# Gated attention and feed-forward block: GpSimd's additions in another order, PSUM operands for VectorE, other homes for row sums

## The edit

In the feed-forward chunks GpSimd does its addition L799 ahead of the two second parts of the chunk before, no longer behind them; L801 stays behind them. In the chunks VectorE's sum L1323 is written to its PSUM bank in place, L1326 reads it there, and the second SiLU (L988) writes bank 7, which L1330 reads. The down projections' scaling is done in PSUM in place, in banks 0 and 1, and TensorE waits for both operations of a tile before its bank is used again. ScalarE normalises the duo's rows into PSUM too (four activations instead of two), and VectorE's four row sums each take one operand from there. The softmax's row sums move from bank 4 into the scores' own banks, and the scores of tile i wait for the inverses of tile i - 2 instead of its shifted scores. VectorE makes four of the fourteen sums of weights (two of s1, two of s2) that GpSimd made, and GpSimd's others come up to one tile later. A SiLU is run once ahead of the chunks. The row sums of duo 1 stand after results 0, 1, 3 and 4 instead of ahead of result 0 and after 0, 1 and 3.

```diff
...
 
         warm_ps = psum[:, 2048:2560]
-        row_sum = psum[:, 2048:2048 + 2 * H].rearrange("p (m h) -> p m h", m=2)
+        row_sum = psum[:, 0:2 * HL].rearrange("p (m n) -> p m n", m=2)[:, :, 0:H]
 
...
 
         def down_ps(i):
-            return bank(7 - i % 2)
+            return bank(i % 2)
 
         def last_ps(n):
 
-            return (bank(0), down_ps(DUO - 1))[n]
+            return (bank(2), down_ps(DUO - 1))[n]
+
+        silu2_ps = bank(7)
+        b12_ps = psum[:, 2048 + HALF:2048 + 2 * HALF]
+        below_ps = psum[:, 2560:2560 + 2 * HALF]
 
 
         worst = part_max[0:1, 0:4]
 
 
         names = ["g_up", "exp_scale", "v_up", "v_down", "tanh_x", "tanh_f",
-                 "attn_gain", "t0", "t1", "h_bound", "h_up", "gate_k", "up_k", "down_k"]
+                 "attn_gain", "t0", "t1", "h_bound", "h_up", "gate_k", "up_k", "down_k", "t_silu"]
 
...
                     sum_of_weights(s1_parts[0:3], ALU.add)
                 elif t == 10:
-                    pool.wait_ge(piece_cast, 2 * PPW)
-                    sum_of_weights(s1_parts[3:], ALU.add)
-                    pool.wait_ge(weight_sums, S1_STEPS)
-                    sum_of_weights(s2_parts[0:1], ALU.subtract)
-                elif t == 11:
-                    sum_of_weights(s2_parts[1:3], ALU.subtract)
+                    pool.wait_ge(piece_cast, PPW + 5)
+                    sum_of_weights(s1_parts[3:4], ALU.add)
                 elif t == 12:
+                    pool.wait_ge(weight_sums, 4)
+                    pool.wait_ge(s1_rest, 2)
+                    sum_of_weights(s2_parts[2:3], ALU.subtract)
+                elif t == 13:
                     sum_of_weights(s2_parts[3:], ALU.subtract)
-                elif t == 13:
+                elif t == 14:
                     sum_of_weights(s3_parts[0:1], ALU.subtract)
-                elif t == 14:
+                elif t == 15:
                     sum_of_weights(s3_parts[1:], ALU.subtract)
...
                 for j in range(JCH):
                     n = p * JCH + j
-                    if j:
-                        second_parts_of_hidden(n - 1)
                     pool.wait_ge(u2_ready, n + 1)
                     pool.wait_ge(p5_copied_again, n + 1)
                     nc.gpsimd.tensor_tensor(gate2_sb, gate2_sb, u2_sb, ALU.add).then_inc(gate2_begun, 1)
+                    if j:
+                        second_parts_of_hidden(n - 1)
                     pool.wait_ge(u3_ready, n + 1)
...
                     act.wait_ge(x_lo_ready, NT)
                 else:
-                    act.wait_ge(x2_lo_ready, 2 * n)
+                    act.wait_ge(x2_lo_ready, 2 * n - 1)
                     act.wait_ge(t_ready, n)
-                for k in range(2):
-                    normalise(xn[k], p * DUO + (1 - k) * TPB + i).then_inc(x2_norm_ready, 1)
+                if n == TPB:
+                    act.wait_ge(u3_ready, JCH)
+                    act.wait_ge(gate2_ready, JCH)
+                above, below = p * DUO + TPB + i, p * DUO + i
+                normalise(b12_ps, above, 0, HALF).then_inc(x2_norm_ready, 1)
+                normalise(row_of("b22"), above, HALF, D).then_inc(x2_norm_ready, 1)
+                normalise(xn[1], below).then_inc(x2_norm_ready, 1)
+                normalise(below_ps, below).then_inc(x2_norm_ready, 1)
 
             def first_part_of_duo_rows(n):
                 if n:
                     act.wait_ge(x2_loaded[0], 16 * n)
-                act.wait_ge(x2_norm_ready, 2 * n + 2)
+                act.wait_ge(x2_norm_ready, 4 * n + 4)
                 nc.scalar.activation(hi_rows(0, OWN_W), xn_both[:, HALF:], ACT.Copy).then_inc(x2_hi_ready, 1)
 
             def first_part_of_duo_sums(n):
                 act.wait_ge(t_ready, n + 1)
+                if n:
+                    act.wait_ge(x2_lo_ready, 2 * n)
                 nc.scalar.activation(hi_rows(OWN_W, ROWS_W), x2_sums[:, :], ACT.Copy).then_inc(x2_hi_ready, 1)
...
                     first_part_of_duo_rows(i - (NT - TPB))
                     first_part_of_duo_sums(i - (NT - TPB))
+
+            act.wait_ge(tanh_ready, 2)
+            nc.scalar.activation(s1("t_silu"), s1("tanh_f"), ACT.Silu)
 
...
                     nc.scalar.activation(gate1_sb, gate1_sb, ACT.Silu, scale=sg[:, j:j + 1]).then_inc(silu_ready[0], 1)
                     act.wait_ge(gate2_ready, n + 1)
-                    nc.scalar.activation(gate2_sb, gate2_sb, ACT.Silu, scale=sg[:, j:j + 1]).then_inc(silu_ready[1], 1)
+                    if n == 0:
+                        act.wait_ge(x1_ready, NT + 1)
+                    else:
+                        act.wait_ge(hidden_ready[1], n)
+                    nc.scalar.activation(silu2_ps, gate2_sb, ACT.Silu, scale=sg[:, j:j + 1]).then_inc(silu_ready[1], 1)
                 first_parts_of_hidden(p * JCH + JCH - 1)
...
 
 
-                dve.wait_ge(x2_norm_ready, 2 * n + 2)
+                dve.wait_ge(x2_norm_ready, 4 * n + 4)
                 if n:
                     dve.wait_ge(x2_hi_ready, 2 * n)
                     dve.wait_ge(x2_lo_ready, 2 * n)
-                nc.vector.tensor_tensor(row_of("t1"), b12_row, row_of("b11"), ALU.subtract).then_inc(t_step, 1)
-                nc.vector.tensor_tensor(row_of("t3"), row_of("b22"), b12_row, ALU.subtract).then_inc(t_step, 1)
+                b11_ps, b21_ps = below_ps[:, 0:HALF], below_ps[:, HALF:2 * HALF]
+                nc.vector.tensor_tensor(row_of("t1"), b12_ps, row_of("b11"), ALU.subtract).then_inc(t_step, 1)
+                nc.vector.tensor_tensor(row_of("t3"), row_of("b22"), b12_ps, ALU.subtract).then_inc(t_step, 1)
                 dve.wait_ge(t_step, 3 * n + 2)
-                nc.vector.tensor_tensor(row_of("t2"), row_of("t3"), row_of("b11"), ALU.add).then_inc(t_step, 1)
+                nc.vector.tensor_tensor(row_of("t2"), row_of("t3"), b11_ps, ALU.add).then_inc(t_step, 1)
                 dve.wait_ge(t_step, 3 * n + 3)
-                nc.vector.tensor_tensor(row_of("t4"), row_of("b21"), row_of("t2"), ALU.subtract).then_inc(t_ready, 1)
+                nc.vector.tensor_tensor(row_of("t4"), b21_ps, row_of("t2"), ALU.subtract).then_inc(t_ready, 1)
 
...
                 if i == NT - LAG:
                     weight_maxima()
+                if i == 10:
+                    dve.wait_ge(piece_cast, 2 * PPW)
+                    for out, in0, in1 in segments(s1_of, a21, a22)[4:]:
+                        nc.vector.tensor_tensor(out, in0, in1, ALU.add).then_inc(s1_rest, 1)
+                elif i == 11:
+                    dve.wait_ge(weight_sums, S1_POOL)
+                    for out, in0, in1 in segments(s2_of, s1_of, a11)[0:2]:
+                        nc.vector.tensor_tensor(out, in0, in1, ALU.subtract).then_inc(s2_begun, 1)
                 if i >= NT - TPB:
...
                 k, scale = n % 2, su[:, n % JCH:n % JCH + 1]
                 dve.wait_ge(p4_filled, n + 1)
+                nc.vector.tensor_tensor(p4_ps, u3_sb, p4_ps, ALU.add).then_inc(up1_ready, 1)
+                dve.wait_ge(up1_ready, n + 1)
+                dve.wait_ge(silu_ready[0], n + 1)
                 if n >= 2:
                     dve.wait_ge(h_lo_ready[0], n - 1)
-                nc.vector.tensor_tensor(hid_sb[0][k], u3_sb, p4_ps, ALU.add).then_inc(up1_ready, 1)
-                dve.wait_ge(up1_ready, n + 1)
-                dve.wait_ge(silu_ready[0], n + 1)
-                nc.vector.scalar_tensor_tensor(out=hid_sb[0][k], in0=hid_sb[0][k], scalar=scale, in1=gate1_sb,
+                nc.vector.scalar_tensor_tensor(out=hid_sb[0][k], in0=p4_ps, scalar=scale, in1=gate1_sb,
                                                op0=ALU.mult, op1=ALU.mult).then_inc(hidden_ready[0], 1)
                 dve.wait_ge(up2_ready, n + 1)
                 dve.wait_ge(silu_ready[1], n + 1)
-                nc.vector.scalar_tensor_tensor(out=hid_sb[1][k], in0=hid_sb[1][k], scalar=scale, in1=gate2_sb,
+                nc.vector.scalar_tensor_tensor(out=hid_sb[1][k], in0=hid_sb[1][k], scalar=scale, in1=silu2_ps,
                                                op0=ALU.mult, op1=ALU.mult).then_inc(hidden_ready[1], 1)
...
                 dve.wait_ge(down_filled, t + 1)
                 dve.wait_ge(out_stored[k], 16 * (t // TPB + 1))
-                nc.vector.tensor_tensor(o_sb[k], down_ps(t), down_row[:, :], ALU.mult).then_inc(down_scaled, 1)
+                nc.vector.tensor_tensor(down_ps(t), down_ps(t), down_row[:, :], ALU.mult).then_inc(down_scaled, 1)
                 dve.wait_ge(down_scaled, t + 1)
-                nc.vector.tensor_tensor(o_sb[k], o_sb[k], x_tile(t), ALU.add).then_inc(out_ready, 1)
+                nc.vector.tensor_tensor(o_sb[k], down_ps(t), x_tile(t), ALU.add).then_inc(out_ready, 1)
 
             duo(0)
-            sums_of_duo_rows(TPB)
             for t in range(DUO):
                 result(t)
-                if t in (0, 1, 3):
-                    sums_of_duo_rows(TPB + 1 + (0, 1, 3).index(t))
+                if t in (0, 1, 3, 4):
```

(48 more changed lines are left out.)

## What the kernel has to compute

```python
def _layernorm(x, axis=-1, eps=1e-05):
    m = jnp.mean(x, axis=axis, keepdims=True)
    v = jnp.var(x, axis=axis, keepdims=True)
    return (x - m) / jnp.sqrt(v + eps)
...
        q_hk = (hidden_q @ Wq.T).reshape(b, s, H, K)
        q_big = jnp.einsum('bshk,hkq->bshq', q_hk, w_kc_q)
...
        scores = jnp.einsum('bhsr,bhlr->bhsl', q_r, k_r)
        attn = jax.nn.softmax(scores, axis=-1)
        ctx_c = jnp.einsum('bhsl,bld->bhsd', attn, kv_rope)
        ctx_lat = jnp.einsum('bhsd,hkd->bshk', ctx_c, w_kc_kv)
        out = ctx_lat.reshape(b, s, H * K) @ Wo.T
...
        def _qlinear(x, wq, scale):
            W = (wq.astype(jnp.float32) - ZERO_POINT) * scale[:, None]
            return jnp.einsum('bsd,hd->bsh', x, W)
        gate = _qlinear(x, wq_gate, s_gate)
        gate = jax.nn.silu(gate)
        up = _qlinear(x, wq_up, s_up)
        return _qlinear(gate * up, wq_down, s_down)
    x = x + jnp.tanh(g_xattn[0]) * _L0_xattn_ref(_layernorm(x, axis=-1), ctx_512, ...)
    x = x + jnp.tanh(g_ffn[0]) * _L0_ffn_ref(_layernorm(x, axis=-1), ...)
    return x
```

## Baseline

| | |
|---|---|
| median of 3 runs | 498.23 us (495.93 to 499.42) |
| the profiled execution, its own time | 499.28 us |
| its span in the profile | 497.3 us |
| granted clock of TensorE, share of full | 0.982 |
| busy: TensorE, VectorE, ScalarE, GpSimd | 464.8, 329.8, 250.5, 261.8 us |
| L1561, the chunks' matmuls with gate and up weights | 544 in the group, 123.3 us busy |
| L799, GpSimd's addition to gate2_sb | 22 times, 1269 ns each |
| L799's starts in chunks 9 and 10 of duo 0 | 332.36 and 338.77 us |
| first L799 and last L799 of duo 0 | 274.16 and 338.77 us |
| first L799 and last L799 of duo 1 | 390.32 and 454.55 us |

### One profiled run, no edit

How to read it: one execution, slowest core, us unless ns; L and a number is a source line. 1 busy time by engine, 2 the same in 40 slices (tenths; PEclk the granted TensorE clock), 3 DMA queues, 4 the chain that set the end, 5 groups by cost and what they waited for, 6 DMA issues and landing times.

```text
span 497.3 us, 6337 instructions
## 1 busy us (share of the span) xinstructions
PE 464.8 (93%) x2202; PEld 224.6 (45%) x2202; DVE 329.8 (66%) x503; ACT 250.5 (50%) x330; POOL 261.8 (53%) x277
## 2 busy tenths in 40 slices
PE   8969999989999999999679999997879999997997
PEld 6614388434444444444224444443324444443444
DVE  1746898763898876759887776666362677775323
ACT  3566967525457544646341766665340566665000
POOL 0000004167767568889980689877432477777000
PEclk9989999999999999999979999999979999999999
DMA  8993023934569867656765000000775000000111
GB/s 282 420 367 163 0 87 105 285 76 86 105 171 188 180 165 163 148 127 129 139 107 95 1 0 2 0 1 2 153 153 139 21 1 0 1 1 0 47 60 65
DMA packets 89903, 52.64 MB, mean 106 GB/s; under 512 B 81553, under 2 KB 82065, under 8 KB 88465
## 3 DMA queue, kind: packets, MB, share of 16 engines
q1 hardware_dynamic: 89584, 52.10, 40.4%
q10 hardware_dynamic: 288, 0.16, 0.1%
HBM read 28.13 MB, written 4.19 MB: 65 GB/s over the span
## 4 chain that ended last, share of the span: by engine, by line
PE 30%; POOL 29%; ACT 12%; DVE 12%; issue 9%; DMA 5%; SPq 1%; DVEq 0%; ACTq 0%; POOLq 0%
PE psum L1593 11%; PE psum L1541 7%; POOL work L799 6%; POOL v_region L789 4%; PE psum L1526 4%; PE psum L1488 4%; DMA v_region<-in_wo 4%; POOL spare L684 3%; DVE work L1326 3%; POOL work L690 3%; DVE work L1323 3%; POOL g_region L789 2%; ACT g_region L824 2%; POOL x_rows L701 2%; ACT g_region L966 2%
## 5 line engine op out<-in xcount | busy, mean ns | idle before, releaser
L1561 PE MATMUL psum<-v_region,g_region 128*128 128x512 f16 x544 | 123.3, 379 | 0.7 <-issue 0.7
L1541 PE MATMUL psum<-v_region,work 128*128 (+1 forms) x384 | 88.7, 390 | 8.0 <-DVE x_res L1208 7.7
L1561 PEld LDWEIGHTS psum<-v_region,g_region 128*128 128x128 f16 x544 | 53.1, 98 | 65.2 <-issue 1.2
L1526 PE MATMUL psum<-g_region,work 128*128 (+1 forms) x360 | 80.0, 379 | 1.3 <-DMA work<-x_parts 1.3
L1541 PEld LDWEIGHTS psum<-v_region,work 128*128 128x128 f16 x384 | 38.3, 100 | 56.5 <-issue 13.9
L1593 PE MATMUL psum<-g_region,v_region 128*128 128x512 f16 (+1 forms) x246 | 59.3, 374 | 3.8 <-DVE spare L1356 3.8
L1526 PEld LDWEIGHTS psum<-g_region,work 128*128 128x128 f16 x360 | 35.1, 98 | 44.1 <-DMA work<-x_parts 1.8
L684 POOL TENSOR_TENSOR spare<-work,spare 128x1024 f16<-128x1024 f32 x16 | 34.5, 2159 | 18.7 <-ACT spare L898 18.7
L1593 PE MATMUL psum<-g_region 128*128 128x512 f16 x128 | 35.5, 379 | 7.6 <-POOL v_region L789 6.5
L799 POOL TENSOR_TENSOR work<-work 128x512 f32<-128x512 f32 x22 | 27.9, 1269 | 25.4 <-ACT work L982 25.4
L868 ACT ACTIVATE work<-x_res,ln_bias,ln_scale 128x512 f32<-128x512 f32 x32 | 24.9, 803 | 28.3 <-POOL x_rows L701 13.3
(11 more groups left out here) (145 smaller groups left out, 790.4 us busy)
## 6 DMA issues: line engine op xcount, KB each, us to landing
work<-in_wffn SPq DMA_DIRECT2D x15, 512.0 KB, 4.7
x_res<-in_wq SPq DMA_DIRECT2D x4, 1024.0 KB, 16.6
out<-spare SPq DMA_DIRECT2D x15, 256.0 KB, 2.0
g_region<-in_wkcq SPq DMA_DIRECT2D x4, 768.0 KB, 15.8
v_region<-in_wo SPq DMA_DIRECT2D x3, 1024.0 KB, 15.8
x_res<-in_x SPq DMA_DIRECT2D x3, 1024.0 KB, 5.2
g_region<-in_wqr SPq DMA_DIRECT2D x4, 384.0 KB, 14.4
g_region<-in_wkckv SPq DMA_DIRECT2D x1, 1024.0 KB, 6.3
```

The source lines that it names most:

```text
L1526: last = nc.tensor.matmul(scores_ps(k)[:, n * 512:(n + 1) * 512], xt[:, m, sx, c, :], g_at(sy, c, b, n), start=c == 0 and sx + sy == 0, st ...
L1541: last = nc.tensor.matmul(out_ps(k), pt[:, m, sx, q, :], v_at(q, sy, b), start=q == 0 and sx + sy == 0, stop=q == PAIRS - 1 and sx == 1)
L1561: last = nc.tensor.matmul(ps, blocks(w, c), operand(o, sx, c), start=begin and c == 0 and (sx, w) == terms[0], stop=end and c == 1 and (sx ...
```

## Expected

It took a ring of the engines other than TensorE to set the feed-forward chunks' pace, lengthened by the change; +16 - 4.8 - 3 = +8 us gave 506 us, range 495 to 514.

## Timing with the edit

Change in run time: +1.9%.

| | before | changed |
|---|---|---|
| median | 498.83 us (495.93 to 499.99, 4 runs) | 508.18 us (505.28 to 509.14, 4 runs) |
| profiled execution, its span | 499.28 us, 497.3 us | 507.3 us, 505.5 us |
| granted clock of TensorE | 0.982 | 0.983 |
| VectorE, ScalarE, GpSimd busy | 329.8, 250.5, 261.8 us | 332.5, 258.0, 253.0 us |

The changed kernel takes 1.0187 times as long, with a 95% interval of 1.0123 to 1.025: slower by 9.35 us by the medians. The spans differ by 8.2 us. GpSimd is busy for less time, not more.

The account below looks back on a forecast made before the run.

Parts of the forecast that it names:

- Main cause: Feed-forward chunks: L799 put first closes a longer loop of waits through GpSimd, VectorE and ScalarE, 7.3 to 7.4 us instead of 6.42.
- strongest doubt: Feed-forward chunks: unseen slack lets them fall to TensorE's 6.05 us, ending near 483 us; faster by over 1% had chance 0.14.
- +16 us for chunks and duo ends: Both duos: nine of ten intervals lengthen by 0.9 us, one shortens by 0.3, each end's wait grows 0.5; about +16 us.
- VectorE's PSUM operands save nothing in this ring but some hundredths: Feed-forward chunks: VectorE reading operands from PSUM shortens the predicted loop of waits by only some hundredths of a us.
- -4.8 us of waits in the first down projections: First down projection: TensorE's 4.8 us of waits for L1356 should go, as row sums are interleaved later with the results.
- -3 us at the end of attention: Before L1541, behind L1208: about 3 of TensorE's 7.7 us go, as VectorE's row sums read PSUM.
- Moving the softmax sums costs nothing, scores return some 15 us later: Attention: softmax sums in the scores' banks cost nothing, since scores return to a bank some 15 us later.

## Review

### Why the prediction was right

It forecast 506 us (495 to 514) and slower by over 1% at 0.70; measured were 508.18 us and 1.0187 times the kernel before. Its three terms were +16, -4.8 and -3 us. It was right in the mechanism and in the three sizes; it missed one effect of the operands, and the clock, whose effects cancelled.

- **Main cause: right.** The prediction said that GpSimd's addition to the gate, put ahead of both second parts, removes one ring of waits and closes a longer one: last addition (L801, now L806), VectorE's product (L1330, now L1360), ScalarE's copy L966 (now L982), its two PSUM copies, first addition (L799, now L802), both second parts (L789, now L794), last addition. It worked out 7.3 to 7.4 us per chunk instead of 6.42; the trace has 7.28. Its strongest doubt was slack in that ring, with an end near 483 us. There is none: in the trace GpSimd waits 2.56 us before the first addition and starts it 0.14 us after ScalarE's second copy. With the old order alone put back in the changed kernel, ten intervals fell from 71.73 to 64.56 us and the kernel from 508.18 to 489.24 us. With one of the two second parts moved behind the last addition, and so out of the ring, its 1.1 us came off nine of ten intervals, and the kernel took 484.76 us.
- **+16 us for chunks and duo ends: right.** Measured 7.12 + 7.39 + 0.47 + 0.50 = 15.5 us.
- **"VectorE's PSUM operands save nothing in this ring but some hundredths": wrong.** In the kernel before, VectorE's product of the first half (L1326, now L1356) does not run beside GpSimd. In the new order it does. In the kernel before with the new order alone, and so with the old SBUF operands, the last addition took 1.71 us instead of 1.27, ten intervals took 75.84 instead of 71.73 us, and the kernel took 525.32 us. By these rows the PSUM operands are worth about 8 us of intervals in the new order (4.1 in each duo); they were not tried apart from the rest of the change. The sum came out right all the same, because it had taken the undisturbed 1.27 us. That is luck.
- **-4.8 us of waits in the first down projections: right, with half of its reason.** Both waits are gone; 0.4 us of TensorE's idle time is left in that stretch. The reason given, the later row sums, carries only the long wait: with the sums back in their old places a wait of 3.3 us came back, the one of 1.0 us did not.
- **-3 us at the end of attention: about right.** TensorE's idle time from 228 us to the first addition was 8.5 us before and 5.9 us in the changed kernel; in the three other kernels with this attention code it was 4.4 to 4.5 us. Its waits for the residual (L1208, now L1228) fell from 7.7 to 1.2 us, but 3.3 us of waiting for transposed probabilities came in their stead. VectorE's first two row sums took up to 1.89 and 2.12 us before and at most 0.43 us after, as the prediction had said; what they alone are worth was not tried apart. The stretch became 5.01 us shorter and not 3, because of the clock.
- **"Moving the softmax sums costs nothing, scores return some 15 us later": not quite.** Two new waits for the row inverses, 1.5 us together, stand early in attention, at 105.9 and 117.2 us.
- **Left out: the clock.** The prediction has no term for it, and it changed in four places. Near the end of attention the kernel before lost about 3.4 us to half the clock (24 matmuls in 7.03 us and 48 in 12.21, at full clock 5.34 and 10.52); the changed kernel lost 1.3 (24 in 6.64 us). In the first down projections the kernel before lost about 2.9 us behind its long wait (33 matmuls in 10 us, at 0.2155 us each 7.1); the changed kernel lost about 2.3 behind the chunks. In the last down projections the changed kernel lost 2.9 us and the kernel before nothing. The two falls behind the chunks come with the longer ring: with the old order put back the clock stayed at 1.00 behind both duos. That is, by these estimates, -2.1, -0.6 and +2.9 us: together next to nothing, as the granted clocks of 0.982 and 0.983 say. Nothing in the prediction foresaw this; it is luck.

The main cause of the measured slowdown is therefore the longer ring through GpSimd, VectorE and ScalarE, 7.28 instead of 6.42 us per chunk and +15.5 us in all, against waits of TensorE that the rest of the change removed: about 4.5 us in the first down projections and 2.6 at the end of attention.

### What to carry to other kernels

When an instruction moves in one engine's list, don't ask only which wait it shortens. Follow the ring once round in the new order, through every engine that runs its list in order (here ScalarE, which reaches its copies only behind the one that waits for VectorE), and add the rows: work that ran beside the ring may now stand in it. Then look at which instructions of VectorE and GpSimd come side by side in the new order, since their old durations need not hold. And if a reorder buys something, try the half step as well: with one of the two second parts behind GpSimd's last addition the changed kernel took 484.76 us, with both ahead of it 508.18, and in the old order 489.24.

### What the runs showed of the hardware

A VectorE product with all operands in SBUF, beside GpSimd's additions, took 1.36 instead of 0.75 us and lengthened an addition from 1.27 to 1.71 us; with one input in PSUM neither was lengthened. VectorE's 256-column row sums of SBUF operands took up to 2.12 us beside GpSimd's 1024-column product; in the changed kernel, with one operand in PSUM, they took 0.41 to 0.43.

TensorE's granted clock stayed at 1.00 after single waits of 2.97 to 3.46 us behind chunks at 6.42 us, in which it had waited next to nothing. It fell to 0.50 after waits of 1.29 and 2.84 us with two matmuls between them, behind chunks at 7.28 us of which five late ones had a wait of 0.75 us each, and it stayed there for 5.5 us after the second. The kernel before with the new order alone, with waits of 1.35 us in its chunks and then 1.9 and 3.3 us, shows the same fall. So does the kernel before behind a wait of 3.8 us within its down projections. The cost of one such fall differs from execution to execution: with the same code the last down projections took 40.26 us in one and 39.01 us in another, and the end of attention differed by up to 3.3 us. What exactly decides it was not tried apart.
